# A separate buffer for the last sequence's normalized rows, and its routing chain three tiles forward in the second expert loop

### What is the reference?

```python
def _L0_ffn_ref(x, Wr, br, W1, b1, W2, b2):          # 8 experts, hidden 512
    scores = jnp.einsum('bsd,de->bse', x, Wr) + br
    _, topk_idx = jax.lax.top_k(scores, 2)
    indicator = jax.nn.one_hot(topk_idx, E).sum(-2)
    weights = jax.nn.softmax(jnp.where(indicator > 0, scores, neg_inf), axis=-1)
    out = jnp.zeros_like(x)
    for i in range(E):
        xi = x * indicator[..., i:i + 1]
        h = jax.nn.relu(jnp.einsum('bsd,dh->bsh', xi, W1[i]) + b1[i])
        yi = jnp.einsum('bsh,hd->bsd', h, W2[i]) + b2[i]
        out = out + yi * weights[..., i:i + 1]
    return out
x = x + 0.5 * _L0_ffn_ref(_layernorm(x), ...)
x = x + _L0_attn_ref(_layernorm(x), ...)             # 16 heads of 8
x = x + 0.5 * _L0_ffn_ref(_layernorm(x), ...)
```

### What does the change do?

The normalized rows of the last sequence get a region of their own, `xr_last`, in the unused end of `xn`, with the same layout as `xr`. ScalarE's and GpSimd's waits for the sends of sequence 6 ahead of writing it are gone. ScalarE's normalization is cut in four pieces of two operations (tiles 11, 12, 16, 17) in place of two of four (tiles 13, 15). Everything that follows for this sequence (standard deviation, shift, transposition, router, top-2, ranks, places, sends, late lists) stands three tiles earlier; the names of its rows stay at tile 12.

```diff
 
         xs2 = rows[:].rearrange("p t j d -> p (t j d)")[:, 0:DEEP * ROW].rearrange("p (a n) -> p a n", a=DEEP)
         w_up2 = xn[:].rearrange("p t d -> p (t d)")[:, 0:AHEAD * W2_AT].rearrange("p (a n) -> p a n", a=AHEAD)
+        xr_last = xn[:].rearrange("p t d -> p (t d)")[:, TT * D - TOPK * BT * ROW:TT * D].rearrange("p (j t n) -> p j t n", j=TOPK, t=BT)
         xsT2 = sb("xsT2", [P, 2, P])
         hT2 = sb("hT2", [P, 2, HC, P])
         ys2 = sb("ys2", [P, DEEP, D])
...
             def send(b, pairs=range(TOPK * BT)):
 
                 wait_alone(pool, filled, 16 * BT * (b + 1), pool_waited)
+                part = xr_last if isinstance(b, int) and b == NB - 1 else xr
                 for i in pairs:
                     j, t = i // BT, i % BT
                     nc.gpsimd.indirect_dma_start(
                         x_slots, bass.IndirectOffsetOnAxis(ap=dest[:, j, t:t + 1], axis=0),
-                        xr[:, j, t, :], None).then_inc(sent, 16)
+                        part[:, j, t, :], None).then_inc(sent, 16)
 
             def name_rows(b):
 
-                pool.wait_ge(sent, 16 * TOPK * BT * b)
-                nc.gpsimd.tensor_copy(xr[:, :, :, D:D + 1].rearrange("p j t o -> p j (t o)"),
+                nc.gpsimd.tensor_copy(xr_last[:, :, :, D:D + 1].rearrange("p j t o -> p j (t o)"),
                                       ids[:, :, BT * b:BT * b + BT]).then_inc(xr_ready, 1)
 
             def attention():
...
                     places(NB - 2)
                 if 2 <= m < 10:
                     send(NB - 2, (m - 2,))
-                if m == 8:
+                if m == 5:
                     pool.wait_ge(var2_ready, NB)
                     nc.gpsimd.tensor_tensor(rstd2[:], var_eps2[:], neg_half[:, 0:BT], ALU.pow).then_inc(rstd2_ready, 1)
                 if m == 12:
                     name_rows(NB - 1)
-                if m == 22:
+                if m == 19:
                     choose(NB - 1)
-                if m == 26:
+                if m == 23:
                     places(NB - 1)
-                if m == 27:
+                if m == 24:
                     pool.wait_ge(xr_first, NB)
                     pool.wait_ge(xr_ready, 2 * NB)
-                if 27 <= m < 35:
-                    send(NB - 1, (m - 27,))
+                if 24 <= m < 32:
+                    send(NB - 1, (m - 24,))
 
                 pool.wait_ge(y_sb, done(NT + m))
                 nc.gpsimd.indirect_dma_start(
...
                 wait(act, route_ps, b)
                 nc.scalar.activation(nT[:], ps_spare, ACT.Copy).then_inc(nT_sb, 1)
 
-            def normalize_last(j):
-
-                if j == 0:
+            def normalize_last(i):
+
+                j = i // 2
+                if i == 0:
                     act.wait_ge(shifted_ready, BY_ACT * 4 // CT + 3)
-                    act.wait_ge(sent, 16 * TOPK * BT * (NB - 1))
-                for t in range(BT):
-                    last = nc.scalar.activation(xr[:, j, t, 0:D], x[:, BT * (NB - 1) + t, :], ACT.Identity,
+                for t in range(2 * (i % 2), 2 * (i % 2) + 2):
+                    last = nc.scalar.activation(xr_last[:, j, t, 0:D], x[:, BT * (NB - 1) + t, :], ACT.Identity,
                                                 bias=shift2[:, t:t + 1], scale=rstd2[:, t:t + 1])
-                last.then_inc(xr_ready if j else xr_first, 1)
+                if i % 2:
+                    last.then_inc(xr_ready if j else xr_first, 1)
 
             def v_out(b, bank=ps_spare):
                 act.wait_ge(v_ps, b + 1)
...
                     rank_out(NB - 2)
                 elif n == 4:
                     turn_attn_out(NB - 1)
-                elif n == 13:
-                    normalize_last(0)
-                elif n == 15:
-                    normalize_last(1)
-                elif n == 17:
+                elif 11 <= n < 13:
+                    normalize_last(n - 11)
+                elif 16 <= n < 18:
+                    normalize_last(n - 14)
+                elif n == 14:
                     nT_out(NB - 1)
-                elif n == 26:
+                elif n == 23:
                     rank_out(NB - 1)
                 elif n == 38:
                     act.wait_ge(gap2_ready, 1)
...
 
             def turn_n(b):
                 pe.wait_ge(xr_first, b + 1)
+                part = xr_last if isinstance(b, int) and b == NB - 1 else xr
                 for j in range(BT):
-                    mm = nc.tensor.transpose(ps_spare[:, j * P:(j + 1) * P], xr[:, 0, j, 0:D], ident[:])
+                    mm = nc.tensor.transpose(ps_spare[:, j * P:(j + 1) * P], part[:, 0, j, 0:D], ident[:])
                 mm.then_inc(nT_ps, 1)
 
             def route(b):
...
                     turn_attn(NB - 1)
                 elif n == 5:
                     project_out(NB - 1)
-                elif n == 16:
+                elif n == 13:
                     pe.wait_ge(o_sb, NB)
                     turn_n(NB - 1)
-                elif n == 17:
+                elif n == 14:
                     route(NB - 1)
-                elif n == 25:
+                elif n == 22:
                     pe.wait_ge(route_sb, NB)
                     rank_of(NB - 1)
                 if n + 2 < NT:
...
                     take_in2(NB - 1)
                 elif n == 8:
                     moments2(NB - 1)
-                elif n == 13:
+                elif n == 10:
                     dve.wait_ge(rstd2_ready, NB)
                     nc.vector.scalar_tensor_tensor(shift2[:], meanvar2[:, :, 0], -1.0, rstd2[:], ALU.mult, ALU.mult).then_inc(shifted_ready, 1)
-                elif 18 <= n < 22:
-                    for m in range(3 * (n - 18), 3 * (n - 18) + 3):
+                elif 15 <= n < 19:
+                    for m in range(3 * (n - 15), 3 * (n - 15) + 3):
                         top2(NB - 1, m)
-                elif 29 <= n < 29 + LATE_STEPS:
-                    late_lists(n - 29)
+                elif 26 <= n < 26 + LATE_STEPS:
+                    late_lists(n - 26)
                 elif n == 37:
                     dve.wait_ge(chosen_ready, (BT + 1) * NB)
                     nc.vector.tensor_tensor(gap2[:], top[:, 1, :], top[:, 0, :], ALU.subtract).then_inc(gap2_ready, 1)
```

### What does the profiler show before the change?

The page is one execution under the profiler, slowest core; times in us unless marked ns, Lnnn a source line. Parts: engine busy times, 40 slices in busy tenths (PEclk is TensorE's granted clock), DMA queues, the critical chain, the costliest instruction groups (busy, mean ns, idle before and its releaser), DMA issues.

```text
span 845.2 us, 19678 instructions
## 1 busy us (share of the span) xinstructions
PE 770.2 (91%) x5042; PEld 535.2 (63%) x5042; DVE 637.1 (75%) x1911; ACT 543.6 (64%) x1181; POOL 421.5 (50%) x568
## 2 busy tenths in 40 slices
PE   3546999999999999999999999999999897998993
PEld 1215998999854555555555555555555387997993
DVE  6784565687688788888898897888888354684687
ACT  3274777666566766766666667767666766675771
POOL 5086667744074524663754743530513347575542
PEclk9856999999999999999999999999999998999997
DMA  8991435622165262463542733624531312222274
GB/s 330 285 226 51 120 83 174 160 62 56 50 198 135 76 206 77 148 170 81 183 132 83 214 100 94 197 56 154 138 109 50 93 49 75 68 83 74 75 235 154
DMA packets 104859, 107.89 MB, mean 128 GB/s; under 512 B 9890, under 2 KB 85026, under 8 KB 102658
## 3 DMA queue, kind: packets, MB, share of 16 engines
q1 hardware_dynamic: 96130, 88.59, 35.9%
q0 software_dynamic: 8640, 18.24, 7.6%
HBM read 42.29 MB, written 53.94 MB: 114 GB/s over the span
## 4 chain that ended last, share of the span: by engine, by line
PE 81%; DVE 8%; issue 4%; ACT 3%; POOL 2%; DMA 2%; DVEq 0%; ACTq 0%; SPq 0%; POOLq 0%
PE psum L1339 15%; PE psum L1351 14%; PE psum L1330 14%; PE psum L1213 8%; PE psum L1224 7%; PE psum L1242 7%; PE psum L1255 6%; PE psum L1287 2%; DVE neg_max L1882 1%; ACT tile_row L1100 1%; PE psum L1176 1%; PE psum L1204 1%; PE psum L1291 1%; PE psum L1304 1%; PE psum L1233 1%
## 5 line engine op out<-in xcount | busy, mean ns | idle before, releaser
L1882 DVE TENSOR_REDUCE neg_max<-psum 128x1 f32<-128x512 f32 x512 | 331.4, 684 | 49.8 <-PE psum L1330 48.9
L1048 ACT ACTIVATE xn<-psum 128x512 f32<-128x512 f32 x512 | 276.1, 596 | 119.5 <-PE psum L1339 117.2
L1339 PE MATMUL psum<-qx,kx 128*128 128x512 f32 x512 | 227.0, 448 | 1.4 <-ACT xn L1048 0.9
L1330 PE MATMUL psum<-kx,qx 128*128 128x512 f32 x512 | 206.9, 404 | 2.8 <-DVE neg_max L1882 1.9
L1339 PEld LDWEIGHTS psum<-qx,kx 128*128 128x128 f32 x512 | 95.6, 188 | 131.0 <-ACT xn L1048 108.5
L1351 PE MATMUL psum<-xn,vx 128*32 128x512 f32 x1024 | 136.4, 605 | 0.7 <-ACT xn L1048 0.7
L1330 PEld LDWEIGHTS psum<-kx,qx 128*128 128x128 f32 x512 | 96.7, 189 | 26.2 <-DVE neg_max L1882 12.4
L773 POOL DMA_INDIRECT y_rows<-ys,row_to x71 | 69.7, 982 | 62.8 <-DVE ys L1798 53.2
L724 POOL DMA_INDIRECT xs<-xn_rows,token x71 | 67.8, 955 | 36.3 <-PE psum L1204 17.8
L1242 PE MATMUL psum<-xsT,xn 128*128 128x128 f32 x568 | 78.0, 282 | 4.9 <-issue 4.3
L1224 PE MATMUL psum<-w_all,hT 128*128 x568 | 77.2, 279 | 1.1 <-issue 1.1
(11 more groups left out here) (240 smaller groups left out, 941.3 us busy)
## 6 DMA issues: line engine op xcount, KB each, us to landing
x_slots<-unfilled SPq DMA_DIRECT2D x32, 576.0 KB
qk_rows<-q_parts SPq DMA_DIRECT2D x16, 512.0 KB
qk_rows<-k_parts SPq DMA_DIRECT2D x16, 512.0 KB
qx<-qk_rows SPq DMA_DIRECT2D x32, 256.0 KB
kx<-qk_rows SPq DMA_DIRECT2D x32, 256.0 KB
rows<-x_slots SPq DMA_DIRECT2D x71, 72.0 KB
w_all<-in_experts SPq DMA_DIRECT2D x8, 578.0 KB, 11.4
y_slots<-ys SPq DMA_DIRECT2D x71, 64.0 KB
```

What stands on the lines that cost most here:

```text
L1048: nc.scalar.activation(probs[:, c % 2, j, :], ps_st[place], ACT.Exp, scale=HD ** -0.5).then_inc(exp_sb, 1)
L1330: nc.tensor.matmul(bank, qx[:, g, j, c * P:(c + 1) * P], kx[:, g, j, :], start=True, stop=True).then_inc(s_ps, 1)
L1339: nc.tensor.matmul(ps_st[place], kx[:, g, j, c * P:(c + 1) * P], qx[:, g, j, :], start=True, stop=True).then_inc(st_ps, 1)
L1882: nc.vector.tensor_reduce(neg_max[:, g % 2, j, c:c + 1], bank, AX.X, ALU.max, negate=True).then_inc(s_max, 1)
```

### How long did it take before?

| | before |
|---|---|
| median of 3 runs | 846.33 us (846.28 to 849.0) |
| the profiled execution's own time | 846.98 us |
| its span | 845.2 us |
| TensorE (PE) busy | 770.2 us, 91% |
| VectorE (DVE) busy | 637.1 us, 75% |
| ScalarE (ACT) busy | 543.6 us, 64% |
| GpSimd (POOL) busy | 421.5 us, 50% |
| chain that ended last | PE 81%, DVE 8%, issue 4%, ACT 3%, POOL 2%, DMA 2% |

### What was predicted before the run?

TensorE was taken to set the pace in the second expert loop, at 1.89 us a tile. Pauses of 6.7 + 5.9 = 12.6 us, less about 0.5 and 0.4, gave 846.3 - 11.7 = 834.6 us, range 833.0 to 838.5.

### Faster or slower?

Change in run time: -1.5%.

| | before | after |
|---|---|---|
| median | 847.16 us (846.28 to 849.0, 4 runs) | 834.34 us (833.62 to 836.11, 4 runs) |
| ratio, 95% interval | | 0.9849 (0.9824 to 0.9873) |
| the profiled execution's own time, its span | 846.98 us, 845.2 us | 834.15 us, 832.4 us |
| PE busy | 770.2 us, 91% | 765.3 us, 92% |
| DVE / ACT / POOL busy | 637.1 / 543.6 / 421.5 us | 637.5 / 542.6 / 421.1 us |

What follows compares the result with a forecast made beforehand.

Steps and rivals of the forecast that it cites:

- 0.9 us for remainders: Taken off the 12.6 us: about half a microsecond for ScalarE's new places, 0.4 for a possible remainder of the second pause.
- First pause: Second expert loop, 706.41 to 722.76: ScalarE's 4.12 us wait for sequence 6's last send and slow matmuls cost about 6.7 us.
- The half microsecond kept back for ScalarE's new places: Second expert loop: about half a microsecond off the gain, though two operations of 0.41 us each fit ScalarE's slack.
- Second pause: Second expert loop, 763.13 to 774.72: sequence 7's late last send delays tile 41; three tiles take 11.59 us, costing 5.9 us.
- less 0.4: At tile 41: 0.4 us off the gain, as the second pause may become a short wait instead.
- about 1 us: Estimated margin of tile 41's data before the need: 1.6 us, reduced because GpSimd has less time to catch up.
- The way to a loss that the prediction weighed: GpSimd behind with scatters: TensorE waits at tiles 22 and 41, slow matmuls after each, 849.5 us; slower overall 0.03.
- three tiles earlier are 5.7 us: Second expert loop: moving three tiles earlier gains 5.7 us, so send to data would end 1.6 us before the need.

### Why was the prediction right?

**The main cause.** TensorE stood still twice in the second expert loop, and both stops came from one DMA stream, GpSimd's indirect sends. A buffer of its own for the last sequence's rows removes the first wait, and the earlier chain of routing work has the last send land before its rows are needed. The loop takes 137.69 us from its first to its last up products in place of 149.63, 11.9 us less; the median went from 847.16 to 834.34 us. The prediction was 834.6 us, from 12.6 us of pauses less 0.9 us for remainders.

**Right in its mechanism, partly lucky in its sum.** The two pauses gave 6.9 and 5.75 us, 12.65 us together, against a forecast of 12.6. The 0.9 us held back was not lost where the prediction looked for it; 0.7 us was lost instead in the last 27 tiles (52.00 us after tile 43's up products in place of 51.33), which it did not name. It also subtracted its 11.7 us from 846.3 us, where the four runs before have a median of 847.16 us, and the traced loop began 0.85 us earlier after the change (677.67 and 678.52), which no run ties to the change. So part of the agreement within 0.3 us is luck.

**First pause: forecast 6.7 us less half a microsecond, measured 6.9 us.** ScalarE waited 4.12 us for the last send of sequence 6 before overwriting the shared buffer; behind that wait stood the weights and hidden layer that TensorE needs. Tiles 10 to 18, by their up products, took 23.93 us before (698.83 to 722.76) and 17.02 us after (698.04 to 715.06). The buffer is the cause: added alone, with all work at its old tiles, it took the kernel from 848.0 to 841.88 us. The smaller pieces and earlier places are not: with all of them kept and the shared buffer put back, ScalarE's wait grew to 7.91 us and TensorE's stop to 7.28 us (845.74 us). What the smaller, earlier pieces and the earlier standard deviation do, not tried one by one, is to take away the last 1.1 us, which with the buffer alone is still lost to one piece of 1.65 us and to a late standard deviation. The half microsecond kept back for ScalarE's new places was not needed: two operations, 0.87 us, fit into its slack, and the tiles stay 1.89 us apart.

**Second pause: forecast 5.9 us less 0.4, measured 5.75 us.** Tile 41 may be loaded only when the last send has landed, and from the start of that send to the use of the rows it took 5.0 to 5.1 us in each kernel that waited: 763.98 to 769.06 before, 757.80 to 762.90 with the buffer alone, 755.61 to 760.64 with the sends put back, 753.93 to 758.95 with two tiles. The chain before shows the parts of it:

```profile
763.98 2.29 DMA x_slots<-xr,dest
...
767.05 1.97 DMA rows<-x_slots
...
769.06 0.47 PE psum L1233
```

The send lands after 2.29 us, SyncE reads its register and issues the load at 767.05, and the rows are there 1.97 us later. The late lists of tiles, which this load needs too, were finished at 760.58 and were not what it waited for. Nothing of it depends on the amount of work left, so it can only be started earlier. For a DMA issued by GpSimd the Trainium skill, "DMA: Bandwidth & Descriptors", section "Anatomy of one DMA — SWDGE (gpsimd) path", gives about 2.0 us fixed plus bytes over 436 GB/s; for the 73,728 bytes of a send that would be 2.2 us, an estimate, and the trace agrees with 2.29 us.

After the change the load goes out at 753.66, and with the same 1.97 us its rows are there at about 755.6 (an estimate), 1.6 us before TensorE asks at 757.22. The prediction said about 1 us, because it took GpSimd to be later without the first pause to catch up in. It was not later: counted from tile 10's up products, and without the 6.9 us of the first pause, the last send moved from 58.24 to 52.55 us, 5.69 us and so the whole of three tiles. It is a deadline, so tiles do not count in proportion: with two tiles forward in place of three TensorE waited 0.28 us for these rows, and the loop was only 0.84 us longer. The way to a loss that the prediction weighed, GpSimd so late that TensorE waits for the choice at tile 22, did not come: from tile 18 to tile 39 TensorE takes 40.37 us before and after.

**Three tiles are 5.7 us only for the whole chain.** The prediction's "three tiles earlier are 5.7 us" holds for the change as it was made, but not for the sends by themselves. With only the eight sends put back by three tiles the last send was 3.8 us later against the tiles (56.37 us after tile 10's up products in place of 52.55), and the kernel lost 1.9 us of loop time (836.87 us), not the 5.5 us that the prediction gave to the second pause. The ranks and places matter as well: GpSimd computes the places for some 2.3 us (728.18 to 730.50 after) and scatters nothing meanwhile, and where the sends follow at once they start later for it. The scatter just ahead of the first send shows it: with the buffer alone, the places directly in front, it starts 2.5 us after VectorE has made its result; with the sends put back, the places three tiles in front, 0.7 us after. That it is the places and not another of the earlier steps was read from the trace and not tried alone.

**The slow matmuls were counted in.** The prediction took each pause from one group of up products to a later one, so that slow matmuls behind it were in the number. About a third of what a pause cost came after it (6.9 us with 4.26 us idle, 5.75 us with 3.98 us idle). In the windows of the kernel before, the stops and what followed:

```profile
708.50:712.70 4.20, 0.00 (x0) 0.00 (x0) 0.39 (x2) 2.34 (x6) 3.29 (x4) 0.79 0.30 84
712.70:716.40 3.70, 3.67 (x17) 3.70 (x18) 0.68 (x3) 2.65 (x8) 2.20 (x4) 0.50 0.16 53
...
765.10:769.00 3.90, 0.00 (x0) 0.00 (x0) 0.29 (x1) 0.51 (x1) 2.91 (x3) 1.00 0.23 71
769.00:772.60 3.60, 3.54 (x17) 3.54 (x18) 0.97 (x4) 1.22 (x3) 1.94 (x2) 0.53 0.42 118
772.60:776.00 3.40, 3.40 (x30) 3.25 (x29) 2.49 (x12) 1.62 (x5) 1.56 (x2) 1.00 0.24 66
```

After about 4 us without a matmul the granted clock is 0.50 and 0.53 in the stretches of 3.7 and 3.6 us that follow, and TensorE makes 17 matmuls in each; at clock 1.00 the same kernel makes 30 in 3.4 us (772.6 to 776). The lower level is 1.2 GHz and the upper 2.4. The Trainium skill, "TensorE: Matmul & The Clock Gate", section "What's actually happening", says that only these two levels exist; the trace agrees, with 2.05 us for the eight matmuls of an up group right after the first stop in place of 1.06.

**What was not forecast, and small.** Near the end of the loop a wait appears that the kernel before did not have:

```profile
801.66 5.78 DMA rows<-x_slots
...
807.49 0.33 PE L1235 MATMUL psum<-ident,rows 128*128 128x128 f32 x1 [0.40 <-DMA rows<-x_slots]
```

It stretches one tile from 1.9 to 2.56 us. The load it waits for took 5.78 us to land in place of the 1.97 us of tile 41's. SyncE issues the row loads and six 512 KB loads of results in turn at that time, the last of these at 800.23; whether this row was held up by them was not tried and stays open.

### What carries over to other kernels?

A buffer shared by two uses is a wait between engines that seem to have nothing to do with each other: look in the waits for an operation released by a DMA that reads the buffer it writes, and look at what stands behind it in the same engine's order. For a deadline (all data sent before the next load) measure the fixed time from the last send to the first use (5.0 to 5.1 us here) and place the last send that much before the need; tiles beyond it should give nothing, which no run here tried. Moving work earlier pays only if what it waits for is earlier too: here the earlier chain with the smaller pieces was worth 2.2 us of loop time without the buffer, the buffer alone 5.7 us, both together 11.9 us.

### What was not expected of the hardware?

A stop of TensorE of 2.05 us left the granted clock at 1.00 and the next group at 1.13 us, where stops of 3.98, 4.26 and 7.28 us were each followed by a group of 1.98 to 2.05 us. So halving the stop at tile 41 saved more than its idle time: with the buffer alone the two tiles from the stop on took 9.46 us (6.20 + 3.26), with 1.93 us less of waiting they took 6.27 us (4.22 + 2.05), 3.2 us less.
